# Routed experts of a gated cross-attention block: the down product in plain fp32 at a register address, and the scatter ahead of the next residual gather

### What is the reference?

```python
normed = layernorm(x) * w + b
xf = normed.reshape(-1, 256)
logits = xf @ router_w                      # 8 experts
top_idx = argmax(logits, -1)
top_score = sigmoid(max(logits, -1))
routed = 0
for e in range(8):                          # gate_w, up_w: 256 x 512; down_w: 512 x 256
    xe = xf * where(top_idx == e, top_score, 0)[:, None]
    routed += (silu(xe @ gate_w[e]) * (xe @ up_w[e])) @ down_w[e]
shared = (silu(xf @ sh_gate) * (xf @ sh_up)) @ sh_down
out = x + tanh(g_ffn) * (x + routed + shared)
```

### What does the change do?

The down product loses its split. It multiplies the fp32 transposed hidden rows by the fp32 weights where they were loaded (`ed`), in four matmuls at an address that depends on the expert's number, which TensorE now reads into a register itself. The rounded copy of the down weights (ScalarE), its rest (GpSimd) and the rest of the hidden rows (VectorE) are gone. The space of `td` goes to the up weights: three rounded buffers and one rest, as gate has. On VectorE the rest of the gate weights moves ahead of `take_who`. GpSimd issues the store of t-1 ahead of the fetch of t+1.

```diff
-            def up(t):
+            def up(t, p):
+                tu = (tu_round[p], tu_rest)
...
             def turn_hidden(t):
                 pe.wait_ge(hrow_ok, t + 1)
-                need(pe, hrt_lo, t)
+                need(pe, hrt_ok, t)
...
+            def expert_of(t):
+                return nc.tensor.value_load(texp_i[0:1, bass.ds(t, 1)], min_val=0, max_val=E - 1)
 
-            def tile_down(t):
-                pe.wait_ge(hrt_hi, t + 1)
-                pe.wait_ge(td_hi, t + 1)
+            def tile_down(t, e):
+                pe.wait_ge(hrt_ok, t + 1)
                 need(pe, orow_ok, t)
-                last = isinstance(t, int) and t + 1 == TILES
-                weights = td_last if last else (td[:, 0, :], td[:, 1, :])
-                for n, (a, w) in enumerate(TERMS):
-                    if n == 1:
-                        pe.wait_ge(hrt_lo, t + 1)
-                    if n == 2 and not last:
-                        pe.wait_ge(td_lo, t + 1)
-                    if n == 2 and last:
-                        pe.wait_ge(td_lo_last, 1)
-                    for f in range(FC):
-                        mm = nc.tensor.matmul(b7[:, 0:D], hrT[:, a, f * P:(f + 1) * P], weights[w][:, f * D:(f + 1) * D],
-                                              start=(n + f == 0), stop=(n + f == 2 + FC - 1))
+                for f in range(FC):
+                    mm = nc.tensor.matmul(b7[:, 0:D], hrT[:, f * P:(f + 1) * P],
+                                          ed[:, bass.ds(e, 1), f, :].rearrange("p a d -> p (a d)"),
+                                          start=(f == 0), stop=(f == FC - 1))
                 mm.then_inc(dt_done, 1)
 
             def tile(t, p, i):
                 gate(t, p)
                 turn_hidden(t - 1)
-                up(t)
+                up(t, p)
+                e = expert_of(t - 1)
                 if not (isinstance(t, int) and t + 1 == TILES):
                     turn_rows(t + 1, (p + 1) % SLOTS, i + (p + 1) // SLOTS)
-                tile_down(t - 1)
+                tile_down(t - 1, e)
...
# ScalarE
-            def round_up(t, e):
-                need(act, ut_done, t)
-                round_expert(e, eu, tu[:, 0, :], tu_hi)
-
-            def round_down(t, e):
...
+            def round_up(t, p, e):
+                need(act, ut_done, t - 2)
+                round_expert(e, eu, tu_round[p][:, :], tu_hi)
...
-            def round_hidden(t):
+            def put_hidden(t):
                 act.wait_ge(ht_done, t + 1)
-                copy(hrT[:, 0, :], b1).then_inc(hrt_hi, 1)
+                need(act, dt_done, t)
+                copy(hrT[:, :], b1).then_inc(hrt_ok, 1)
...
# VectorE
-            def rest_hidden(t):
-                ve.wait_ge(hrt_hi, t + 1)
-                nc.vector.tensor_tensor(hrT[:, 1, :], b1, hrT[:, 0, :], ALU.subtract).then_inc(hrt_lo, 1)
-
...
-                rest_hidden(t - 1)
+                if following is not None:
+                    rest_gate(t + 1, (p + 2) % SLOTS, following)
                 take_who(t, (p + 1) % SLOTS, i + (p + 1) // SLOTS)
                 if following is not None:
-                    rest_gate(t + 1, (p + 2) % SLOTS, following)
                     rest_rows(t + 1)
...
# GpSimd
-            def rest_down(t, e):
-                pool.wait_ge(td_hi, t + 1)
-                nc.gpsimd.tensor_tensor(td[:, 1, :], ed[:, bass.ds(e, 1), :, :].rearrange("p a k f -> p (a k f)"),
-                                        td[:, 0, :], ALU.subtract).then_inc(td_lo, 1)
-
...
-            pool.wait_ge(dn_done, 2 * G)
-            rest_down(0, expert_of(0))
             pool.wait_ge(resid_out, 16 * G)
             fetch(0)
             for t in range(TILES):
-                if 0 < t < TILES - 1:
-                    rest_down(t, e)
-                if t + 2 < TILES:
-                    e = expert_of(t + 1)
+                if t > 0:
+                    store(t - 1)
                 if t + 1 < TILES:
                     fetch(t + 1)
-                if t > 0:
-                    store(t - 1)
             store(TILES - 1)
```

More of the change, by code:

```diff
@@ L184, in build @@
         tg_rest = sb("tg_rest", [P, KC * FF], F32R, scope=s2)
[L185 to L188, removed]
+        tu_round = [sb(f"tu_round{p}", [P, KC * FF], F32R, scope=s2) for p in range(SLOTS)]
+        tu_rest = sb("tu_rest", [P, KC * FF], F32R, scope=s2)
         gact = sb("gact", [P, FF], scope=s2)
@@ L191, in build @@
         xsT = sb("xsT", [P, 2, KC * P], F32R, scope=s2)
-        hrT = sb("hrT", [P, 2, FC * P], F32R, scope=s2)
+        hrT = sb("hrT", [P, FC * P], scope=s2)
         lg = sb("lg", [S, GB, E], scope=s2)
@@ L277, in build @@
         tg_hi, tg_lo, tu_hi, tu_lo = sem("tg_hi"), sem("tg_lo"), sem("tu_hi"), sem("tu_lo")
-        td_hi, td_lo, td_lo_last = sem("td_hi"), sem("td_lo"), sem("td_lo_last")
         gt_done, ut_done, gact_ok, hrow_ok = sem("gt_done"), sem("ut_done"), sem("gact_ok"), sem("hrow_ok")
-        ht_done, hrt_hi, hrt_lo = sem("ht_done"), sem("hrt_hi"), sem("hrt_lo")
+        ht_done, hrt_ok = sem("ht_done"), sem("hrt_ok")
         dt_done, orow_ok = sem("dt_done"), sem("orow_ok")
@@ L789, in up @@
                     for k in range(KC):
-                        mm = nc.tensor.matmul(b4, xsT[:, a, k * P:(k + 1) * P], tu[:, w, k * FF:(k + 1) * FF],
+                        mm = nc.tensor.matmul(b4, xsT[:, a, k * P:(k + 1) * P], tu[w][:, k * FF:(k + 1) * FF],
                                               start=(n + k == 0), stop=(n + k == 3))
@@ L822, in tile @@
                 turn_hidden(t - 1)
-                up(t)
+                up(t, p)
+                e = expert_of(t - 1)
                 if not (isinstance(t, int) and t + 1 == TILES):
                     turn_rows(t + 1, (p + 1) % SLOTS, i + (p + 1) // SLOTS)
-                tile_down(t - 1)
+                tile_down(t - 1, e)
             pe.wait_ge(y_ok, 2 * G)
+            pe.wait_ge(rk, RANK_STEPS)
+            pe.wait_ge(exp_in, 16 * 3 * E)
             turn_rows(0, 0, 0)
             gate(0, 0)
-            up(0)
+            up(0, 0)
             turn_rows(1, 1, 0)
@@ L840, in _ @@
             turn_hidden(TILES - 1)
-            tile_down(TILES - 1)
+            tile_down(TILES - 1, expert_of(TILES - 1))
         @block.scalar
@@ L1061, in tile @@
                 first = isinstance(t, int) and t == 0
-                if not first:
-                    this = expert_of(t)
                 if not last:
@@ L1068, in tile @@
                 if not first:
-                    round_hidden(t - 1)
+                    put_hidden(t - 1)
                 gate_silu(t)
@@ L1072, in tile @@
                     round_rows(t + 1)
-                    round_up(t + 1, following)
-                if not first:
-                    round_down(t, this)
+                    round_up(t + 1, (p + 1) % SLOTS, following)
                 if not further:
@@ L1080, in _ @@
             round_gate(0, 0, e)
-            round_up(0, e)
-            round_down(0, e)
+            round_up(0, 0, e)
             round_gate(1, 1, expert_of(1))
@@ L1091, in _ @@
                 tile(TILES - SLOTS + p, p)
-            round_hidden(TILES - 1)
+            put_hidden(TILES - 1)
         @block.vector
@@ L1482, in rest_gate, with rest_up @@
                 rest_expert(e, eg, tg_round[p][:, :], tg_rest[:, :], tg_lo)
-            def rest_up(t, e):
+            def rest_up(t, p, e):
                 ve.wait_ge(tu_hi, t + 1)
-                rest_expert(e, eu, tu[:, 0, :], tu[:, 1, :], tu_lo)
+                need(ve, ut_done, t)
+                rest_expert(e, eu, tu_round[p][:, :], tu_rest[:, :], tu_lo)
             def rest_rows(t):
@@ L1526, in tile @@
                 if following is not None:
[L1527 to L1530, removed]
+                    rest_up(t + 1, (p + 2) % SLOTS, following)
                 finish_rows(t - 1, p, i)
@@ L1534, in _ @@
             rest_gate(0, 0, e)
-            rest_up(0, e)
+            rest_up(0, 0, e)
             take_who(0, 0, 0)
@@ L1541, in _ @@
             rest_rows(1)
-            rest_up(1, e)
+            rest_up(1, 1, e)
             for p in range(SLOTS):
@@ L1547, in _ @@
                     tile(SLOTS * i + p + 1, p, i)
-            e = expert_of(TILES - 1)
             for p in range(SLOTS - 1):
                 tile(TILES - SLOTS + p + 1, p, TILES // SLOTS - 1)
-            rest_hidden(TILES - 1)
             finish_rows(TILES - 1, SLOTS - 1, TILES // SLOTS - 1)
@@ L1694, in fetch @@
                                              bounds_check=T - 1, oob_is_err=False).then_inc(resid_in[p], 16)
-            def expert_of(t):
-                return nc.gpsimd.value_load(texp_i[0:1, t:t + 1], min_val=0, max_val=E - 1)
-            def rest_down(t, e):
-                pool.wait_ge(td_hi, t + 1)
-                nc.gpsimd.tensor_tensor(td[:, 1, :], ed[:, bass.ds(e, 1), :, :].rearrange("p a k f -> p (a k f)"),
```

(1 more changed line is left out.)

### Where does the old version spend its time?

One profiled execution on the slowest core, in us unless ns is written; L12 is line 12 of the kernel. 1 busy time (PEld: TensorE's weight loads), 2 busy tenths in 40 slices (PEclk: granted clock), 3 DMA queues, 4 the chain that ended last, 5 costly groups with the idle time before them and its releaser, 6 DMA issues. The chain is left out here.

```text
span 581.3 us, 13552 instructions
## 1 busy us (share of the span) xinstructions
PE 490.6 (84%) x4632; PEld 393.4 (68%) x4632; DVE 404.2 (70%) x860; ACT 288.4 (50%) x430; POOL 244.9 (42%) x185
## 2 busy tenths in 40 slices
PE   4476785999999999999989978999968888878872
PEld 3343463788778778787867756788857766666661
DVE  3864863777887788778857848765546877777762
ACT  3324162666665566666636552112135766666760
POOL 9416410111111111111101444234482999999984
PEclk9778596999999999999989978999998999999998
DMA  9529997668697886869966603411241111112100
GB/s 223 139 62 265 245 276 145 128 144 215 141 219 149 186 202 145 215 142 217 247 132 155 210 2 116 174 33 32 80 121 45 50 55 49 50 53 60 54 13 8
DMA packets 79282, 75.54 MB, mean 130 GB/s; under 512 B 30794, under 2 KB 70158, under 8 KB 79248
## 3 DMA queue, kind: packets, MB, share of 16 engines
q1 hardware_dynamic: 76464, 69.57, 49.2%
q0 software_dynamic: 2784, 5.52, 3.1%
HBM read 52.99 MB, written 23.91 MB: 132 GB/s over the span
## 5 line engine op out<-in xcount | busy, mean ns | idle before, releaser
L1214 DVE TENSOR_REDUCE negmax<-single 112x1 f32<-112x375 f32 x256 | 126.8, 536 | 21.1 <-PE single L548 19.3
L930 ACT ACTIVATE pT<-pair 128x896 f32<-128x896 f32 (+1 forms) x96 | 87.9, 916 | 43.4 <-PE pair L571 38.0
L548 PE MATMUL single<-kst,qst 96*112 96x375 bf16 x256 | 74.1, 358 | 21.8 <-DMA qst<-q_parts_dram 14.2
L1646 POOL TENSOR_TENSOR scaled<-turned,rec 128x448 f32<-128x448 f32 x16 | 15.1, 941 | 179.8 <-DVE rec L1232 179.8
L571 PE MATMUL pair<-qst,kst 98*128 98x112 bf16 x768 | 55.5, 216 | 6.1 <-ACT pT L930 5.1
L548 PEld LDWEIGHTS single<-kst,qst 96*112 96x112 bf16 x256 | 29.1, 135 | 41.0 <-DVE negmax L1214 17.9
L815 PE MATMUL single<-td,hrT 128*128 128x256 f32 x240 | 38.1, 296 | 21.2 <-POOL td L1702 21.2
L571 PEld LDWEIGHTS pair<-qst,kst 98*128 98x128 bf16 x768 | 41.9, 100 | 16.8 <-issue 6.2
L1582 POOL TENSOR_TENSOR kp<-kr,kp 128x375 bf16<-128x375 f32 x32 | 28.0, 878 | 52.0 <-ACT kp L847 52.0
L1702 POOL TENSOR_TENSOR td<-ed,td 128x1024 fp32r<-128x1024 f32 x20 | 48.7, 2436 | 1.7 <-ACT td L847 1.0
L589 PE MATMUL single<-pT,vst 128*17 128x112 f32 (+1 forms) x1536 | 48.4, 269 | 0.0
(11 more groups left out here) (186 smaller groups left out, 997.8 us busy)
## 6 DMA issues: line engine op xcount, KB each, us to landing
k_parts_dram<-kp SPq DMA_DIRECT2D x32, 281.2 KB, 3.3
kst<-k_parts_dram SPq DMA_DIRECT2D x32, 281.2 KB, 4.2
kst<-k_parts_dram SPq DMA_DIRECT2D x32, 187.5 KB, 4.5
qst<-q_parts_dram SPq DMA_DIRECT2D x32, 168.0 KB, 5.2
cin<-in_ctx SPq DMA_DIRECT2D x16, 256.0 KB
eu<-in_L_ffn_up_w SPq DMA_DIRECT2D x8, 512.0 KB, 6.2
ed<-in_L_ffn_down_w SPq DMA_DIRECT2D x8, 512.0 KB, 6.9
eg<-in_L_ffn_gate_w SPq DMA_DIRECT2D x8, 512.0 KB, 7.1
```

The costliest lines, as they stand in the source:

```text
L548: nc.tensor.matmul((b2, b3)[h % 2][0:S, 0:NK], qst[p][0:ROWS, h * S:(h + 1) * S], kst[p][0:ROWS, h * NK:(h + 1) * NK], start=True, stop=Tr ...
L930: nc.scalar.activation(pT[hh][0:n, c, :].rearrange("p (a n) -> p a n", a=2), pair[0:n, :].rearrange("p (a n) -> p a n", a=2)[:, :, 0:4 * S ...
L1214: nc.vector.tensor_reduce(negmax[:, h:h + 1], (b2, b3)[h % 2][0:S, 0:NK], AX.X, ALU.max, negate=True).then_inc(red, 1)
```

### How long did it take before?

| what | value |
|---|---|
| median of three runs | 591.65 us (591.27 to 593.18) |
| span of the profiled execution, first to last instruction | 581.3 us |
| PE / DVE / ACT / POOL busy | 490.6 / 404.2 / 288.4 / 244.9 us |
| mean granted TensorE clock | 0.937 of full speed |
| stage 483 to 555 us (expert tiles): POOL / PE / DVE / ACT busy | 66.61 / 58.25 / 54.55 / 47.99 of 72 us |

### What happened to the run time?

The kernel now needs 3.4% less time.

The changed kernel takes 569.99 us (median of four runs, 566.89 to 573.01), against 591.46 us for the kernel before: ratio 0.9659, 95% interval 0.9615 to 0.9703. That is 21.5 us faster; the forecast was 573 us.

A forecast was written before the change was run, and what follows sets the result against it. The prediction took GpSimd to bound the steady tiles at 6.5 us and TensorE next, at 4.87 + 0.15 + 0.35 = 5.4 us. Seventeen tiles save 18.7 us; with the ends, 591.65 - 18.5 gives about 573 us, between 567 and 583.

The forecast's parts named there:

- The forecast's mechanism: Steady expert tiles: GpSimd's fetch, store and down-weight subtraction set the 6.5 us period; the change takes 2.38 us off GpSimd.
- The new limit: Steady expert tiles: TensorE becomes the limit, 4.87 us gate to gate before added costs, new period 5.4 us.
- The price of the plain fp32 product: TensorE's down product: four plain fp32 matmuls about 1.8 us against 1.67 us for twelve rounded, adding 0.15 us a tile.
- The register load: On TensorE between up and down: allowed 0.2 to 0.6 us a tile, 0.35 us in the sum.
- a drained queue: Register load drains TensorE's queue; with fp32 address computation over 1.7 us a tile, period 6.7 us, about 595 us; slower: chance 0.05.
- 18.5: Total saving in us taken off 591.65 us: 17 tiles x (6.5 - 5.4) = 18.7 us, adjusted for first and last tiles.
- The ends: First expert tiles lose some tenths of a microsecond; last tiles gain about as much and a little more.
- What was left on GpSimd: GpSimd in a steady tile without the subtraction: about 4.1 us, less than TensorE needs.

The follow-up runs named there:

- half of the rest and store first: Kernel before with the down-weight subtraction on half the columns (all tiles but first and last) and the store of t-1 ahead of the fetch of t+1: 557.64 us, ratio 0.9507.

### Why the forecast held, and which of its terms were mis-sized

**The main cause.** In the kernel before, GpSimd set the pace of the expert tiles: the subtraction for the down weights (2.38 us), the fetch (1.84) and the store (1.76), one after the other, 6.47 us a tile with gaps of 0.02 to 0.31 us. The change takes the subtraction away, and a tile falls to 5.16 us. TensorE and ScalarE in a steady tile of the kernel before:

```profile
477.48 0.74 PE L815 MATMUL single<-td,hrT 128*128 128x256 f32 x4 [1.16 <-POOL td L1702]
...
478.06 0.62 PE L779 MATMUL single<-tg_round,xsT 128*128 128x512 f32 x2
...
478.35 1.06 ACT L847 ACTIVATE td<-ed 128x1024 fp32r x1 [1.61 <-PE single L815]
...
484.53 0.62 PE L779 MATMUL single<-tg_round,xsT 128*128 128x512 f32 x2
```

TensorE waits 1.16 us for the subtraction. Its single buffer is not what holds it: ScalarE's rounded copy, which it needs, was done at 478.35 + 1.06 = 479.41 us, and GpSimd began the subtraction at 481.52 us, after its fetch and its store.

That GpSimd's work, and not the work that the other engines lost, is the cause is shown from both sides. With an idle subtraction of the same size put back on GpSimd, which nothing reads, the changed kernel took 591.68 us, all of the gain lost (there TensorE waits by way of VectorE, whose rest of the gate weights took 4.08 us beside it; in the kernel before, VectorE makes up only 0.2% of the chain of waits between 480 and 560 us). With the old kernel's subtraction cut to half its columns, and all work of the other engines kept, the kernel fell to 0.988 of its time; with the store ahead of the fetch as well, it fell to 0.951, more than the whole gain of the change. The forecast's mechanism was this one, and it was right.

**The new limit.** The forecast took TensorE as the next limit, with 4.87 us a tile read from an early tile that waited for nothing, plus what the new product adds. Right: in the changed kernel the chain of waits between 480 and 560 us is TensorE for all but 0.8%, and with the subtraction halved and the store ordered first the split kernel ran at 4.88 us a tile.

**The price of the plain fp32 product.** The forecast allowed 0.15 us a tile over the twelve rounded matmuls. It is 0.29 us: with a fixed expert and no register load the period was still 5.16 us, against 4.87. In the chain of waits the four products take 1.73 us, 0.43 us each, and the twelve rounded ones 1.43 us. The forecast had set 1.81 us, scaled from the shared expert and near the 1.73, against a row's 1.67 us, a busy time that overlaps its neighbours. Starts of groups would have misled as well: from the down product's to the next gate's it is 1.50 us before and 1.54 us after, as most of the difference falls ahead of the down product's start. The Trainium skill, "FP8 and Floating Point Precision", section "TensorE Precision Notes", has true fp32 as four passes through the array; an estimate by that from the up product's 1.40 us for six matmuls of 512 columns is 1.87 us for the four products, and the trace has 1.73, somewhat less.

**The register load.** The forecast allowed 0.35 us (0.2 to 0.6) for TensorE's own register load and named a drained queue as the strongest way to lose. It costs less than 0.01 us a tile: without the load and the register address the mean period was 5.162 us, with them 5.163. The two errors have opposite signs: 0.50 us were allowed together and 0.29 used, so the period came out at 5.16 us and not 5.4. That they partly cancel was luck: 17 tiles times 0.35 us are 6.0 us too much, and the product's 17 times 0.14 us took 2.4 us off that. Seventeen tiles times 1.31 us are 22.3 us, which is what the expert part lost (143.6 to 121.3 us); the forecast had 18.5. The ends nearly cancel, as was forecast, but the first three tiles lost more than some tenths: they took 16.24 us against 14.78, and what follows the last gate took 17.3 us against 18.4.

**What was left on GpSimd.** The forecast left 4.1 us a tile there, with the old durations. Only 2.86 us were left (1.54, a gap of 0.30, 1.02): store and fetch grow shorter when less of a subtraction is still to run on VectorE as they start. It did not matter here, since GpSimd waits 2.30 us a tile either way.

**The order of store and fetch.** The forecast gave it no term, and in this change it has none that shows: done alone it left the kernel at 1.0003 of its time, undone alone in the changed kernel the period stayed at 5.16 us. It is not idle in general. Row numbers, fetch, store, its landing and the next row numbers form a loop, which took 6.02 us when the subtraction was halved; with the store first as well, the mean period went from 5.97 to 4.88 us. Why the loop does not bind in the changed kernel with the fetch first is only read from its trace: the fetch takes 1.02 us there and not 1.48, as VectorE's rest of the gate weights is done before the row numbers are copied, and the store 1.33 to 1.49 us in most tiles and not 1.76. That move on VectorE was not tried by itself.

### What carries over to other kernels?

When an engine's operations in one repeating unit add up to the unit's period, take work off that engine and read the next limit from a unit in which the first had not yet set in; here an early tile gave 4.87 us, and the split kernel freed of GpSimd's limit ran at 4.88. Compare the cost of two groups of matmuls on one measure, best whole units or pieces of the chain of waits: here busy times put 0.22 us between the two down products (1.67 and 1.89), starts 0.04 us (1.50 and 1.54), the chain 0.30 us, and whole tiles 0.29 us. Look also for a loop of dependences that is just shorter than the sum (here 6.0 us beside 6.5): it decides how much of a cut is paid out, and a change of order that is worth nothing before the cut can be worth a full microsecond a tile after it.

### What did the runs show of the hardware?

VectorE's subtractions with two inputs in SBUF and GpSimd's instructions hinder each other. VectorE's rest of the gate weights took 1.23 us in the changed kernel, and 4.08 us when GpSimd's idle subtraction ran beside it: it ended at 507.03 us, 1.09 us after GpSimd's had ended at 505.94. The Trainium skill, "SBUF — State Buffer", section "SBUF: two separate sides", has the port that the two share as an exclusive lock, held for the whole instruction by whichever starts first. The trace agrees as to the end: with the port GpSimd's until 505.94 us, the rest would end at 507.17 by that rule. But it lists VectorE's instruction at 502.95 us, 0.62 us ahead of GpSimd's, and why VectorE's had to wait is not shown.

The issue of an indirect gather was affected too: 1.84 us before, 1.02 us in the changed kernel, and 1.81 us again with the idle subtraction in place. What counted was the subtraction still running on VectorE when the issue started: with 0.64 us of one left a store took 1.54 us, with 0.93 us left 1.83 us. A store that started ahead of the subtraction took 1.04 us, and the subtraction its 1.22 us, though they overlapped (half of the rest and store first):

```profile
500.70 1.04 POOL L1709 DMA_INDIRECT out<-resid,who  x1 [0.16 <-issue]
...
500.94 1.22 DVE L1476 TENSOR_TENSOR tg_rest<-eg,tg_round 128x1024 fp32r<-128x1024 f32 x1
```

So an instruction's price on GpSimd is not a constant, and a sum from old durations is an upper bound when work that shares its port moves away.

A register load on TensorE between two groups of matmuls, with a moving operand at the address it gives, cost less than 0.01 us a tile (5.163 us with it, 5.162 us without).
